# Experts in double units, a first load over two queues, and an attention term moved to TensorE, in a fused token, attention and expert kernel

## What was changed

- **Experts** run in 15 double units of 8 tiles (896 positions as two sides of 448), the last with one unit. For each expert, `up_product` makes three rounded passes (fp32r: high x high, low x high, high x low) for both sides, each side in a bank of its own. `down_product` of the step 3 before (`LAG`) follows each, one side on each 64-column half, so a step issues 6 rounded matmuls on row halves and then 2 fp32 matmuls on column halves. `turn_out` runs once per double unit: a bias product of 512 columns and 4 products of 128 columns. The weights come in two loads per double unit, four experts each, of 1792 bytes contiguous instead of 14336, and a buffer holds one half of the experts. VectorE splits x into high and low (`split_x`) once per double unit, and the first-product weights once (`low_weights`, in the far-score chain). The late gate steps move.
- **Start.** ScalarE's queue issues half of the first loads. `conv(0)` waits for the two image loads and the weights of three chunks; the rest is waited for at chunk 3. Pair 0 is taken out of the loop, with `conv(1)` inside it and one Newton step instead of three; the 22 steps now end in pair 7 with three steps, where before that pair had one.
- **Attend.** TensorE adds the self part by a third product with the identity (fp32, 112x256) into the bank of the far product. VectorE's sum is written to `h` directly and the statistics to their place; line 1538 and ScalarE's two copies go.

```diff
+NM = (NU + 1) // 2
+LAG = 3
-    places = [(m, e) for m in range(1, 6) for e in range(4, 8)]
+    places = [(m, e) for m in range(5) for e in (1, 3, 7)]
+def step_of(i, k):
+    return NSTEP * (i - 1) + 1 + k
...
-        ew1_c = wts_f[:, 0:1024]
+        ew1_hi, ew1_lo = wts[:, 0:1024], wts[:, 1040:2064]
+        x_hi = [stack[:, xs0 + i * UN:xs0 + (i + 1) * UN] for i in range(2)]
+        x_lo = [stack[:, xs0 + (2 + i) * UN:xs0 + (3 + i) * UN] for i in range(2)]
...
+            sp.dma_start(w1_at[0:C, 0:3], w1_in[0:C, 0:3, 0:C]).then_inc(s["d_w1"], 16)
+            sp.dma_start(xa[0][0], pair[0][:, PW:PW + XW]).then_inc(s["d_first"], 16)
+            sp.dma_start(w1_at[0:C, 3:5], w1_in[0:C, 6:9:2, 0:C]).then_inc(s["d_w1b"], 16)
             load_xc(0, 0)
...
+            def weights_up(w):
+                m, half = w // 2, w % 2
+                t = units_of(m) * UT
+                sp.wait_ge(d_cwr[m // 2], 16)
+                if w >= 2:
+                    sp.wait_ge(s["e_gm"], 8 * (w - 1))
+                rows = cw_rows[2 * m * UT * E:(2 * m * UT + t) * E, :]\
+                    .rearrange("(o t h r) c -> o h t (r c)", o=1, h=2, r=4)[:, half]
+                sp.dma_start(cw_b[half][:, 0:t * 4 * TP].rearrange("p (t c) -> p t c", t=t), rows.to_broadcast([128, t, 4 * TP]))\
+                  .then_inc(d_cw[half], 16)
...
+            for w in range(2 * NM):
+                if w == 2:
+                    weights_down(1)
+                if w == 14:
+                    weights_down(2)
+                weights_up(w)
+                if w % 2 == 0 and w >= 4:
+                    store(w // 2 - 2)
...
-                pe.wait_ge(d_x[i % XBUF], 96 * (i // XBUF + 1))
+                else:
+                    pe.wait_ge(s["d_w1"], 32)
+                    pe.wait_ge(s["d_first"], 32)
                 for k in range(CHUNKS):
+                    if i == 0 and k == 3:
+                        pe.wait_ge(s["d_w1b"], 32)
+                        pe.wait_ge(d_x[0], 64)
...
+            gate_in(0, 0)
+            gate_in(0, 1)
+            largest_row()
+            conv(1)
+            spread_bound()
+            gate_in(0, 2)
+            residual(0)
+            gate_in(0, 3)
+            gate_in(0, 4)
+            refine(0)
+            taps_out(0, 0)
+            taps_out(0, 1)
+            for i in range(1, PAIRS):
+                residual(step_of(i, 0))
...
-                    pe.matmul(ps[0:TP, 4 + p, 0:256], dwT[p], vseg, start=True, stop=True).then_inc(s["y_ps"], 1)
+                    pe.matmul(ps[0:TP, 4 + p, 0:256], dwT[p], vseg, start=True, stop=False)
+                    wait(pe, "y_self2", i + 1)
+                    pe.matmul(ps[0:TP, 4 + p, 0:256], ident[0:TP, 0:TP], self_part[p], start=False, stop=True).then_inc(s["y_ps"], 1)
...
+            def up_product(m, e):
+                if e == 0:
+                    pe.wait_ge(s["e_x"], m + 1)
+                if 8 * m + e >= 2:
+                    pe.wait_ge(s["e_g"], 2 * (8 * m + e) - 2)
+                n = units_of(m) * TU
+                for step, (w, x) in enumerate(((ew1_hi, x_hi), (ew1_lo, x_hi), (ew1_hi, x_lo))):
+                    for side in range(2):
+                        rows = slice(side * C, (side + 1) * C)
+                        mm = pe.matmul(ps[:, e % 2 * 2 + side, 0:n], w[rows, e * HID:(e + 1) * HID], x[m % 2][rows, 0:n],
+                                       start=(step == 0), stop=(step == 2))
+                        if step == 2:
+                            mm.then_inc(s["e_h"], 1)
+            def down_product(m, e):
+                if e == 0 and m >= 2:
                     pe.wait_ge(s["e_yt"], m - 1)
+                pe.wait_ge(s["e_gm"], 2 * (8 * m + e) + 2)
+                for side in range(2):
+                    mm = pe.matmul(ps[side * C:(side + 1) * C, 4 + m % 2, 0:units_of(m) * TU], ew2_sb[:, e * C:(e + 1) * C],
+                                   act_of(m, e, side), start=(e == 0), stop=(e == E - 1))
                 mm.then_inc(s["e_w"], 1)
...
+            for k in range(E * NM + LAG):
+                m, e = k // E, k % E
+                if m < NM:
+                    up_product(m, e)
...
+                if k >= LAG:
+                    down_product((k - LAG) // E, (k - LAG) % E)
...
+                if m >= 1 and e == LAG + 1 and m < NM:
+                    turn_out(m - 1)
...
+            act.dma_start(w1_at[C:128, 0:3], w1_in[C:128, 3:6, 0:C]).then_inc(s["d_w1"], 16)
+            act.dma_start(xa[0][1], pair[1][:, PW:PW + XW]).then_inc(s["d_first"], 16)
+            act.dma_start(w2_sb, tok_w2).then_inc(s["d_w2"], 16)
...
+            def gelus(m, e):
+                if 8 * m + e >= 4:
+                    act.wait_ge(s["e_w"], 8 * m + e - 3)
...
-                    dve.tensor_tensor(new_h[p], far_part[p], self_part[p], ALU.add).then_inc(s["y_h"], 1)
...
+            def weigh(m, e):
+                if e % 4 == 0:
+                    dve.wait_ge(d_cw[e // 4], 16 * (m + 1))
...
             for m in range(NM):
                 for e in range(E):
                     weigh(m, e)
                     if (m, e) in GATE_AT:
                         gate_step(2, GATE_AT[m, e])
+                    if e == 5 and m >= 1:
                         add_out(m - 1)
+                    if e == 2 and m + 1 < NM:
+                        split_x(m + 1)
```

More of the change, by code:

```diff
@@ L371, in build @@
         self_part = [work[0:TP, 3816 + i * 256:3816 + (i + 1) * 256] for i in range(2)]
-        new_h = [work[0:TP, 4328 + i * 256:4328 + (i + 1) * 256] for i in range(2)]
-        bn_u = [work[0:TP, 4840 + i * 24:4840 + (i + 1) * 24] for i in range(2)]
         TU = 2 * TP
@@ L526, in weights_down, with store @@
                       .then_inc(d_cwr[g], 16)
-            def weights_up(m):
-                sp.wait_ge(d_cwr[m // 4], 16)
-                if m >= 2:
-                    sp.wait_ge(s["e_gm"], E * (m - 1))
-                row = cw_rows[m * UT * E:(m + 1) * UT * E, :].rearrange("(o r) c -> o (r c)", o=1)
-                sp.dma_start(vx[:, m % 2 * E * UN:(m % 2 + 1) * E * UN], row.to_broadcast([128, E * UN]))\
-                  .then_inc(d_cw[m % 2], 16)
+            def weights_up(w):
[8 more added lines that the diff above has]
+                  .then_inc(d_cw[half], 16)
+            def store(m):
+                sp.wait_ge(s["e_out"], m + 1)
+                for j in range(2 * m, min(2 * m + 2, UNITS)):
+                    sp.dma_start(out[:, j * TP:(j + 1) * TP, :].rearrange("b p c -> p b c"), unit(h[0:TP, :], j))\
+                      .then_inc(s["d_out"], 16)
             sp.wait_ge(s["f_dw"], 1)
@@ L825, in _ @@
             pe.wait_ge(s["f_vsb"], 2)
+            pe.wait_ge(s["g_lo"], 2)
             pe.wait_ge(s["d_carry"], 16)
@@ L871, in turn_weights @@
                 mm.then_inc(s["g_cwps"], 1)
-            def hidden(m, half):
-                if 2 * m + half >= 1:
-                    pe.wait_ge(s["e_g"], E * m + 4 * half - 2)
-                for step, (lower, upper) in enumerate(((1, 0), (3, 2), (0, 1), (2, 3))):
-                    if step == 1 and 2 * m + half >= 1:
-                        pe.wait_ge(s["e_g"], E * m + 4 * half)
-                    if step >= 2:
-                        pe.wait_ge(s["e_half"], 4 * (2 * m + half) + 2 * step - 2)
-                    for side, q in ((0, lower), (1, upper)):
-                        rows = slice(side * C, (side + 1) * C)
-                        e = 4 * half + q
-                        mm = pe.matmul(ps[:, q, 0:UN].rearrange("p (n s c) -> p n s c", s=2, c=TP)[:, :, side],
-                                       ew1_c[rows, e * HID:(e + 1) * HID], all_t[rows, m * TU:(m + 1) * TU],
-                                       start=True, stop=True)
-                        mm.then_inc(s["e_h" if step >= 2 else "e_half"], 1)
@@ L890, in second @@
-            def second(m, half):
-                if half == 0 and m >= 2:
-                    pe.wait_ge(s["e_yt"], m - 1)
-                for e in range(4 * half, 4 * half + 4):
-                    pe.wait_ge(s["e_gm"], E * m + e + 1)
-                    rows = slice(e % 2 * C, (e % 2 + 1) * C)
-                    mm = pe.matmul(ps[rows, 4 + m % 2, 0:UN], ew2_sb[:, e * C:(e + 1) * C], act_g[e],
-                                   start=(e < 2), stop=(e >= E - 2))
+            def up_product(m, e):
[6 more added lines that the diff above has]
+                    for side in range(2):
+                        rows = slice(side * C, (side + 1) * C)
+                        mm = pe.matmul(ps[:, e % 2 * 2 + side, 0:n], w[rows, e * HID:(e + 1) * HID], x[m % 2][rows, 0:n],
+                                       start=(step == 0), stop=(step == 2))
+                        if step == 2:
+                            mm.then_inc(s["e_h"], 1)
@@ L1624, in _ @@
             biased(*GROUPS[0])
+            split_x(0)
             ahead = 6
```

306 lines of the change are left out of this document (159 added, 147 removed).

## What the kernel has to compute

```python
# token layer, t = 3x3 patches of the image (576 numbers per position)
h1  = relu(t @ W1 + b1)
s   = sigmoid(h1 @ W2 + b2)
h   = (t * s) @ W3 + b3                 # then the text tokens are appended
# attention with a Haar basis of 7 columns, scores standardized over the visible positions
h   = h + attn(layernorm(h))
# experts: 8 of 64 -> 128 -> 64, the two with the highest probability are added
x   = layernorm(h)
cw  = top-2 of softmax(x @ gate_w + gate_b), else 0
h   = h + sum_e cw[:, e] * (gelu(x @ w1[e] + b1[e]) @ w2[e] + b2[e])
```

## The kernel as it stood

| | us |
|---|---|
| median of three runs | 674.6 (674.17 to 675.0) |
| profiled execution, its own time | 675.72 |
| its span, first to last instruction | 673.9 |
| TensorE busy, of the span | 587.3 (87%) |
| VectorE busy | 462.2 (69%) |
| ScalarE busy | 357.2 (53%) |
| GpSimd busy | 39.6 (6%) |

### Its profile

One profiled execution on the slowest core, in us unless ns is written; L12 is line 12 of the kernel. 1 busy time (PEld: TensorE's weight loads), 2 busy tenths in 40 slices (PEclk: granted clock), 3 DMA queues, 4 the chain that ended last, 5 costly groups with the idle time before them and its releaser, 6 DMA issues.

```text
span 673.9 us, 10039 instructions
## 1 busy us (share of the span) xinstructions
PE 587.3 (87%) x3597; PEld 336.8 (50%) x3597; DVE 462.2 (69%) x1142; ACT 357.2 (53%) x826; POOL 39.6 (6%) x63
## 2 busy tenths in 40 slices
PE   4899999999999657872488489899999999999997
PEld 1555555455555333332245288655555555555554
DVE  1467777678888797766799957577555555555553
ACT  1254545477777649703354433655655555555553
POOL 0000000000000000000477400000000000000000
PEclk9599999999999858985655555799999999999999
DMA  5422632222220002000100005166666576666660
GB/s 147 112 64 69 208 90 65 64 65 65 65 65 1 1 0 82 0 5 0 31 1 2 0 0 223 72 224 236 249 224 233 213 285 238 243 237 235 232 232 21
DMA packets 30397, 77.48 MB, mean 115 GB/s; under 512 B 18331, under 2 KB 22200, under 8 KB 26488
## 3 DMA queue, kind: packets, MB, share of 16 engines
q1 hardware_dynamic: 30347, 76.83, 33.2%
HBM read 73.09 MB, written 3.74 MB: 114 GB/s over the span
## 4 chain that ended last, share of the span: by engine, by line
PE 74%; DVE 19%; ACT 3%; issue 2%; SPq 1%; DMA 0%; DVEq 0%; ACTq 0%
PE ps L885 15%; PE ps L896 14%; PE ps L608 9%; PE ps L648 9%; PE ps L637 7%; PE ps L909 4%; PE ps L774 3%; PE ps L906 3%; PE ps L677 3%; DVE work L1538 3%; DVE work L1521 2%; PE ps L861 2%; DVE work L1527 1%; DVE work L1532 1%; PE ps L852 1%
## 5 line engine op out<-in xcount | busy, mean ns | idle before, releaser
L1136 ACT ACTIVATE vx<-ps,bias 128x448 f32<-128x448 f32 x232 | 128.2, 635 | 95.3 <-PE ps L885 95.3
L1653 DVE TENSOR_TENSOR vx<-vx 128x448 f32<-128x448 f32 x232 | 132.4, 620 | 63.7 <-ACT vx L1136 62.0
L885 PE MATMUL ps<-stack_f,wts_f 64*128 64x224 f32 x928 | 105.6, 367 | 1.8 <-ACT vx L1136 1.0
L958 ACT ACTIVATE work<-ps,bias 128x448 f32<-128x448 f32 x140 | 78.3, 637 | 43.5 <-PE ps L637 43.5
L896 PE MATMUL ps<-vx 128*64 128x448 f32 x464 | 100.4, 552 | 0.0
L1248 DVE TENSOR_TENSOR work<-work,vx 128x448 f32<-128x448 f32 x140 | 79.9, 615 | 22.5 <-ACT work L958 22.4
L885 PEld LDWEIGHTS ps<-stack_f,wts_f 64*128 64x128 f32 x928 | 75.7, 187 | 33.4 <-ACT vx L1136 21.5
L608 PE MATMUL ps<-vx,wts_f 128*64 128x448 f32 x280 | 62.8, 588 | 9.3 <-DMA vx<-in_pair_dram 9.3
L648 PE MATMUL ps<-work,w_sb 128*64 128x448 f32 x280 | 59.7, 558 | 0.0
L896 PEld LDWEIGHTS ps<-vx 128*64 128x64 f32 x464 | 28.3, 136 | 43.0 <-issue 42.8
L608 PEld LDWEIGHTS ps<-vx,wts_f 128*64 128x64 f32 x280 | 18.9, 144 | 44.3 <-issue 43.8
(11 more groups left out here) (234 smaller groups left out, 885.7 us busy)
## 6 DMA issues: line engine op xcount, KB each, us to landing
vx<-cw_rows SPq DMA_DIRECT2D x29, 1792.0 KB, 7.3
vx<-in_pair_dram SPq DMA_DIRECT2D x28, 291.0 KB, 3.2
vx<-in_pair_dram SPq DMA_DIRECT2D x56, 116.0 KB, 3.5
out_dram<-h SPq DMA_DIRECT2D x28, 112.0 KB
work<-in_table_dram SPq DMA_DIRECT2D x1, 1780.0 KB, 10.2
work<-in_table_dram SPq DMA_DIRECT2D x1, 839.0 KB, 4.4
cw_rows<-stack_f SPq DMA_DIRECT2D x7, 56.0 KB, 1.8
wts_f<-in_tok_w_dram SPq DMA_DIRECT2D x1, 320.0 KB, 3.2
```

The source lines that it names most:

```text
L885: mm = pe.matmul(ps[:, q, 0:UN].rearrange("p (n s c) -> p n s c", s=2, c=TP)[:, :, side], ew1_c[rows, e * HID:(e + 1) * HID], all_t[rows, ...
L958: act.activation(gates[2 * k + side], ps[:, 1 + g % 2 * 2 + side, 0:UN], ACT.Sigmoid, bias=b2_sb[:, k:k + 1]).then_inc(s["s_sig"], 1)
L1136: act.activation(act_g[e], ps[:, e % 4, 0:UN], ACT.Gelu, bias=eb1_sb[:, e:e + 1]).then_inc(s["e_g"], 1)
L1653: dve.tensor_tensor(g4, g4, cw_b[m % 2][:, :, e], ALU.mult).then_inc(s["e_gm"], 1)
```

## Measured

New time over old: 0.9606, so faster.

The changed kernel takes 648.15 us (median of four runs, 647.74 to 648.81); the kernel before, run beside it on the same chip, 674.8. The ratio is 0.9606, with a 95% interval of 0.9589 to 0.9623. The forecast was 646 in a range of 632 to 668. The profiled execution of the changed kernel has 648.15 us of its own and a span of 646.3.

A forecast was written before the change was run, and what follows sets the result against it. TensorE was taken to bound the experts and VectorE attend. Terms -8.8 (start, Newton steps), +.6 (weights' split), -10.2 (attend), +1.1 (gate), -11.1 (experts) sum to -28.4: 647.3 profiled, 646 median, range 632 to 668.

The forecast's parts named there:

- Start, Newton steps and split, forecast -8.2 together: Pair 1 at 27.5 instead of 37.6 us, -10.1; Newton steps in pair 7, +1.3; splitting the weights, +.6.
- the far bound of -12: Start: the largest gain allowed for pair 1 beginning earlier, in a range of -12 to -6 around -10.1 us.
- Newton steps in pair 7 and the weights' split, +1.9: Two more Newton steps of .67 us in pair 7, +1.3; two 512-column VectorE subtractions for the weights, +.6.
- Attend, -10.2: Attend: TensorE's clock rises and stays, GpSimd sets 1.40 us per position against 1.79, ending at 371.8 instead of 382.
- Rival B: Attend: TensorE's clock stays low or swings; total 652 at a mean period of 1.6, 667 at 2.16; chance .20.
- Gate stage, +1.1: Gate stage: two 448-wide operations of `split_x` stand on VectorE ahead of the gate steps, +1.1 us (0 to 1.1).
- Experts, -11.1: Experts: double unit 15.6 against 16.58 us, 14 save 13.7; fill, lower clock and drain cost 2.6.
- Rival D: Experts: the fixed .3 us per step is half hidden by earlier weight loads, 17 us less, total 629; chance .10.
- E: Change falls short in one place: .22 per change of mode gives 660, or a start at 30.5; chance .14.
- the signs beside the sizes: Experts: TensorE waits for nothing, half a load lands near 8.2 us, and no weighing waits for DMA.
- Rival C: Experts: the weights' short pieces make it slower, binding above 7.1 us a load; 687 at half rate; chance .06.
- the forecast's bound of +6: Experts, last unit of 224 columns: up to +6 us if a rounded product of this width ran at fp32's rate.

The follow-up runs named there:

- wait_all: Changed kernel, but `conv(0)` waits for all six image loads and all weights, loads still on two queues: 653.44 us.
- one_queue: Changed kernel, but SP's queue issues all first loads, interleaved; `conv(0)` still waits for two images and three chunks of weights: 655.25 us.
- pool_one_op: Changed kernel with one GpSimd operation per position in attend instead of two, leaving out the addition of the residual h: 644.51 us.
- self_on_dve: Changed kernel with the self part added by VectorE again and TensorE's third product gone; ScalarE's copies stay away: 658.92 us.
- pairs: Changed kernel with TensorE's blocks reordered to two up blocks, then two down blocks, same work: 629.48 us, ratio 0.9318.
- fp32_up: Changed kernel with one fp32 up product per side instead of three rounded passes, low parts left out, splits kept: 662.84 us.
- long_pieces: Changed kernel with each half load of weights reading one contiguous run, same bytes but the wrong experts: 649.71 us.
- self_on_both: Changed kernel with the self part added by VectorE again, while TensorE still makes a third product into a bank nobody reads: 662.96 us.
- pool_four: Changed kernel with four GpSimd buffers for the self part instead of two, GpSimd starting before the split of the far weights: 646.25 us.
- pairs_pool_four: Changed kernel with two up then two down blocks, plus four GpSimd buffers and GpSimd's earlier start: 625.65 us, ratio 0.9273.
- norm_first: Changed kernel with the norm of the first Newton matrix finished before the first gate chunk again: 649.26 us.

## Review

### Why the prediction was right, point by point

The two largest misses cancel: the start gave 2.2 us more than forecast and the experts 2.65 less. That the whole span came out within .8 us of the sum, 27.6 against 28.4, is in part luck.

**Start, Newton steps and split, forecast -8.2 together: measured -10.4.** The landing came at 5.97 against 6.0, for the reason given: two images and not six are waited for (wait_all), at the front of their queues. That it was right to .03 us is luck: the 6.0 was taken between two bounds, without a row, and ten executions with the same loads have it at 5.69 to 7.06. That the queues matter mostly for the images of `conv(1)` was not in the prediction (one_queue). The rest of the term was mis-sized: the forecast let `conv(0)` take the old 7.1 us and added 1.1 for a lower clock in `conv(1)`; it took 5.98, the first gate came at 13.86 instead of 15.0, and pair 1 at 25.30 (the chain) instead of 27.5. That is .3 beyond the far bound of -12. In six other executions of the same code pair 1 came at 27.0 to 28.2, beside the forecast, and in two at 24.7 and 25.6.

**Newton steps in pair 7 and the weights' split, +1.9: measured +1.96** between pair 1 and attend. No run takes the two apart.

**Attend, -10.2: measured -10.04.** Each step held: GpSimd at 1.39 is late next (pool_one_op), VectorE's lost operation is the gain (self_on_dve), the clock rises some 7 us into the stage, where some 5 was forecast, and stays: in the changed kernel PEclk is .65 from 321 to 325 and 1.00 after.

```profile
321.00:325.00 4.00, 4.00 (x17) 3.10 (x16) 2.31 (x11) 1.04 (x5) 2.83 (x5) 0.65 0.00 0
```

The clock did decide, as the prediction has it: the first positions at .50 came round on TensorE in 2.11 us (319.37 to 321.48, starts of the third product), the 2.16 of the forecast, and at 1.00 in no more than 1.17 (pool_one_op). Rival B, the low clock, did not happen.

**Gate stage, +1.1: measured +1.26.** No run tests what it is made of.

**Experts, -11.1: measured -8.45.** The step that failed is a size: a double unit of 15.6 (15.64 before rounding) measured 15.80, from steps of 1.71 instead of 1.70 and 2.10 instead of 2.04 for the turn back; 14 x .2 = 2.8 covers the 2.65 us missing. The prices behind it, a fixed part of .19 and .13 to .16 per block and .20 and .76 per pair, were measured by pairs as .20, .14, .20 and .76. The .76 does not follow from the two rows named for it, though: two column pairs in 1.65 and five in 4.06 give .80 each and .04 fixed by subtraction, a down block of .84 and a total near 640. That the .90 was right the runs show, the prediction's rows did not. Rival D, a hidden fixed part, falls, and so does E, as a change costs .17 in the mean and not .22, and the period is not the old pair's 16.58. The prediction's account of the saving holds: the turn backs went from 3.08 to 2.10, the up blocks from 6.84 to 6.48, the down blocks from 6.60 to 7.20. With fp32 up blocks the new order loses (fp32_up), as eight of them are 7.60. Of the signs beside the sizes one was wrong: weighing does wait for DMA, 12.9 us in all, and it costs next to nothing (long_pieces). Rival C, the short pieces as the bound, needed a transfer of 7.1 us. The DMA share of .73 among the experts makes 11.5 us of a period of 15.80; less the 1.4 for the rest that is 5.1 a load, the forecast's figure, though the pieces lengthen the landing by 1.4 us.

**The last unit** has 224 columns, and its blocks follow each other without a wait of TensorE until the last turn back:

```profile
632.86 0.60 PE L937 MATMUL ps<-vx 128*64 128x224 f32 x4
633.39 0.59 PE L926 MATMUL ps<-stack,wts 64*128 64x224 f32 x6
633.91 0.60 PE L937 MATMUL ps<-vx 128*64 128x224 f32 x4
```

A down block of half the columns comes .53 before the next block and not .90, an up block .52 and not .81. So rounded products keep their rate at this width, and the forecast's bound of +6 did not happen. It also prices the changes a second way: if half the columns stream in half the time, .16 and .23 are left for the fixed parts, near the .14 and .20 of pairs.

**Not tried:** the new place of the Newton steps by itself, and the higher clock in attend without other changes.

### What to carry to other kernels

When TensorE is full and its work alternates between two ways of using the array, price each change from the trace (blocks of one against blocks of two) and group the work: here paying the .34 us once per two steps instead of at every step was worth 19 us, more than the whole change had gained among the experts. When an operation is taken from the engine that binds, look who is next and what that one waits for at the ends of the stage. And a new wait on an engine with slack should be tested for cost before it is mended: 12.9 us of waiting for weights were worth less than half a microsecond.

### What the runs showed that was not expected

**The clock at the start is not the same in every execution.** In the profiled executions of the same start code, `conv(0)` took 5.7 to 6.3 us in some (the changed kernel, pairs, fp32_up) and 6.5 to 7.0 in others (self_on_dve, self_on_both, long_pieces, pool_one_op, pool_four, pairs_pool_four). In the latter group the gate chunks and part of `conv(1)` ran slow too: from `conv(0)` to pair 1 took 21.2 to 21.8 us against 19.0 to 19.6. That is up to 2.8 us without an edit to the start, so small edits are better compared stage by stage than by totals. The landing differs too: `conv(0)` began at 5.69 us in fp32_up, 6.79 in long_pieces and 7.06 in norm_first, all with the same loads.

**PEclk can't be read at the very start.** Windows of the changed kernel in `conv(0)` and in `conv(1)`:

```profile
8.00:10.00 2.00, 2.00 (x8) 0.69 (x6) 1.77 (x9) 1.28 (x1) 0.00 (x0) 1.00 1.10 290
...
16.00:18.00 2.00, 2.00 (x14) 0.71 (x10) 1.76 (x4) 0.95 (x2) 0.00 (x0) 1.00 0.82 225
```

Both say 1.00, but the same products come 8 in 2 us in the one and 14 in the other. Ahead of the first change that the trace holds, the rate of the products is the better clock.

**One product more per position went with the higher clock.** From 337 to 341 TensorE is at 1.00 in self_on_both and busy 2.85 of 4.0 us, at .50 in self_on_dve and busy 3.62: the busy time at the lower clock is stretched by the clock itself, so a busier row is not a denser engine.
